# Two pipelined attentions: ScalarE's fp16 copies of the divided sums move two to three steps later

### Which function is being tuned?

```python
h = concat([tokens(x), txt], axis=1)                     # 16 images x 164 rows x 256
h = h + attn0(layernorm(h)); h = h + ffn0(layernorm(h))
h = h + attn1(layernorm(h)); h = h + ffn1(layernorm(h))

def attn0(x):                                            # attn1: its own norm and projections,
    q, k, v = split(x @ w_qkv)                           # scores clipped to -10..10, out * 0.1 + x
    q, k = layernorm(q), layernorm(k)                    # per head of 16
    att = softmax(q @ k.T / sqrt(16))                    # 16 heads
    out = att @ v                                        # the weighted sums
    return out @ w_proj
```

### What does the change do?

ScalarE's high copies (`high_out`) of parts 0, 1, 2 go from steps 15, 23, 31 to 15 + LAG, 23 + LAG and, for part 2, to step LAG - 1 of the next tile; part 3 goes from step 5 + LAG to 7 + LAG of the next tile. That is steps 17, 25, 1, 9 in the first attention and 18, 26, 2, 10 in the second. GpSimd's low part 2 moves with it, from the end of a tile's program to the next tile's, and the last tile's part 2 goes into the feed-forward stage behind.

```diff
@@ act_step
-                if i and g == 5 + self.LAG:
+                if i and g == self.LAG - 1:
+                    self.high_out(act, l, 2)
+                if i and g == 7 + self.LAG:
                     self.high_out(act, l, 3)
...
-                if g in (15, 23, 31):
-                    self.high_out(act, i, (g - 15) // 8)
+                if g in (15 + self.LAG, 23 + self.LAG):
+                    self.high_out(act, i, (g - 15 - self.LAG) // 8)
@@ pool_tile (first attention)
                 if i:
+                    self.low_out(p, l, 2)
                     self.low_out(p, l, 3)
...
                     self.ln.steps(p, l)
-                self.low_out(p, i, 2)
@@ scalar, first slot of each feed-forward (att0 and att1 alike)
                         if (i, m) == (0, 0):
+                            att0.high_out(act, LAST, 2)
                             att0.far_halves(act, LAST, 3)
@@ gpsimd, second slot of each feed-forward (att0 and att1 alike)
                             att0.ln.pool_lo(p, LAST - 1)
+                            att0.low_out(p, LAST, 2)
@@ gpsimd, tile 0 of the second attention
                         att1.low_qk(p, 2, range(4))
-                        att1.low_out(p, 0, 2)
```

More of the change, by code:

```diff
@@ L1926, in _ @@
                         if (i, m) == (0, 0):
+                            att1.high_out(act, LAST, 2)
                             att1.far_halves(act, LAST, 3)
@@ L2097, in _ @@
                             att1.ln.pool_lo(p, LAST - 1)
+                            att1.low_out(p, LAST, 2)
                         if (i, m) == (0, 2):
```

### What did one profiled run look like?

One profiled execution on the slowest core, in us unless ns is written; L12 is line 12 of the kernel. 1 busy time (PEld: TensorE's weight loads), 2 busy tenths in 40 slices (PEclk: granted clock), 3 DMA queues, 4 the chain that ended last, 5 costly groups with the idle time before them and its releaser, 6 DMA issues.

```text
span 924.0 us, 17960 instructions
## 1 busy us (share of the span) xinstructions
PE 754.3 (82%) x6360; PEld 438.9 (48%) x6360; DVE 648.2 (70%) x1537; ACT 515.4 (56%) x1095; POOL 379.2 (41%) x612
## 2 busy tenths in 40 slices
PE   1855889888898888787988997777787978798996
PEld 1643655454554544333655763343344434345664
DVE  8974675858667685843676577788888888867443
ACT  2556446646564655454444564566677766554553
POOL 7313123464553543214363473223334432354653
PEclk9979688998989988777998998799999998769998
DMA  9005333142140403000000047054145423000111
GB/s 260 2 1 102 45 105 75 31 91 55 22 75 2 75 8 69 1 2 1 1 1 1 15 89 164 1 104 74 37 68 89 68 52 44 1 1 17 30 30 45
DMA packets 64857, 45.12 MB, mean 49 GB/s; under 512 B 9600, under 2 KB 63456, under 8 KB 64768
## 3 DMA queue, kind: packets, MB, share of 16 engines
q1 hardware_dynamic: 64768, 43.97, 23.8%
HBM read 30.34 MB, written 13.43 MB: 47 GB/s over the span
## 4 chain that ended last, share of the span: by engine, by line
PE 41%; DVE 24%; issue 13%; ACT 9%; POOL 5%; SPq 1%; DMA 1%; POOLq 0%; DVEq 0%; ACTq 0%
PE bank L902 6%; PE bank L887 5%; DVE pr L1082 5%; POOL r L1709 4%; PE bank L1407 4%; PE bank L847 4%; DVE rden L1093 4%; PE bank L813 4%; PE bank L867 4%; PE bank L923 3%; DVE nd L1090 3%; DVE rown L1099 2%; PE bank L249 2%; PE bank L1422 2%; PE bank L832 2%
## 5 line engine op out<-in xcount | busy, mean ns | idle before, releaser
L887 PE MATMUL bank<-qs,ks 114*128 114x328 f16 (+1 forms) x512 | 158.2, 336 | 32.6 <-ACT pr L978 19.3
L1056 DVE TENSOR_REDUCE mx<-bank 82x3 f32<-82x492 f32 (+1 forms) x192 | 113.5, 606 | 52.2 <-PE bank L847 51.1
L902 PE MATMUL bank<-pr,vp 82*32 82x164 f32 x2048 | 138.9, 348 | 12.7 <-ACT pr L981 12.4
L978 ACT ACTIVATE pr<-bank 82x328 f32<-82x328 f32 x256 | 107.0, 436 | 54.9 <-PE bank L887 53.1
L1082 DVE TENSOR_SCALAR pr<-bank 82x328 f32<-82x328 f32 x256 | 113.5, 483 | 20.7 <-PE bank L887 19.9
L1137 POOL TENSOR_TENSOR ol<-on,oh 128x164 f16<-128x164 f32 x64 | 31.8, 497 | 194.8 <-ACT oh L1015 194.8
L981 ACT ACTIVATE pr<-pr 82x1312 f32<-82x1312 f32 x64 | 82.9, 1296 | 35.3 <-DVE pr L1082 34.9
L847 PE MATMUL bank<-ks,qs 112*128 112x164 f16 x512 | 76.7, 262 | 21.7 <-DVE mx L1056 20.1
L887 PEld LDWEIGHTS bank<-qs,ks 114*128 114x128 f16 (+1 forms) x512 | 49.1, 102 | 90.8 <-ACT pr L978 32.3
L902 PEld LDWEIGHTS bank<-pr,vp 82*32 82x32 f32 x2048 | 43.2, 115 | 85.6 <-issue 52.2
L1015 ACT ACTIVATE oh<-on 128x164 f16<-128x164 f32 x64 | 21.7, 339 | 106.6 <-DVE on L1103 106.6
(11 more groups left out here) (227 smaller groups left out, 1624.8 us busy)
## 6 DMA issues: line engine op xcount, KB each, us to landing
qs<-bounce SPq DMA_DIRECT2D x112, 82.0 KB, 3.2
ks<-bounce SPq DMA_DIRECT2D x112, 82.0 KB, 4.1
bounce<-qkh SPq DMA_DIRECT2D x32, 164.0 KB, 2.3
bounce<-qkl SPq DMA_DIRECT2D x32, 164.0 KB, 2.8
out<-r SPq DMA_DIRECT2D x8, 320.0 KB
r<-in_txt SPq DMA_DIRECT2D x4, 512.0 KB, 9.9
r<-in_L_ffn_w SPq DMA_DIRECT2D x2, 1024.0 KB, 7.9
xs<-in_x SPq DMA_DIRECT2D x3, 576.0 KB, 6.8
```

The costliest lines, as they stand in the source:

```text
L887: pe.matmul(self.expb[g % self.ER][:, 0:T].rearrange("p (h q) -> p h q", h=2), ks_flat[par][0:self.KX, k0:k0 + P], qs_pair[par][0:self.KX, ...
L902: m = pe.matmul(self.avb[c][32 * jj:32 * jj + 32, hh * S:(hh + 1) * S], vp[par][:, bb, kt, c * JJ + jj, hh, :], pr[:, t % PR, jj, hh * S:( ...
L978: act.activation(pr[:, t % PR, jj, :], self.expb[g % self.ER][0:SH, 0:T], ACT.Exp, scale=DH ** -0.5).then_inc(s["ex"], 1)
L1056: v.tensor_reduce(mx[:, bb, qt, 8 * hh + p0:8 * hh + p0 + n], self.maxb[u % 2][0:SH, 0:n * S].rearrange("p (h k) -> p h k", h=n), AX.X, AL ...
```

### How fast was the old version?

| what | value |
|---|---|
| three runs | 923.92, 925.12, 929.41 us |
| profiled execution: time / span | 925.71 us / 924.0 us |
| granted TensorE clock, mean | 0.897 |
| busy: PE / VectorE / ScalarE / GpSimd | 754.3 / 648.2 / 515.4 / 379.2 us |
| share of busy: PE / VectorE / ScalarE / GpSimd | 82% / 70% / 56% / 41% |

### What happened to the run time?

New time over old: 0.9958, so close to no change.

The changed kernel takes 922.0 us (median of 20 runs, 914.34 to 925.28), the kernel before 924.52 us beside it (20 runs, 920.23 to 929.41). The ratio is 0.9958, 95% interval 0.994 to 0.9977: a gain of 0.4%, clear of noise. Of the mean times (924.74 and 920.84 us) that is 3.9 us, about half of the 8 us that were forecast; the two medians lie only 2.5 us apart. The profiled execution has a span of 919.3 us at a granted clock of 0.918, the one before 924.0 us at 0.897. This pair does not show the gain by itself: of the 4.7 us between the spans, two stages outside the attentions give 5.2 us, at a higher granted clock (ahead of the first attention 111.0 to 108.5 us, clock 0.85 to 0.91; the first feed-forward 140.4 to 137.7 us, clock 0.95 to 0.98). The first attention is 2.8 us shorter, and the second attention and the rest are 3.3 us longer.

A forecast was written before the change was run, and what follows sets the result against it. TensorE sets the pace of the first attention and shares it with VectorE in the second; ceiling 30.8 us, 3.3%. Terms: 925 - 6 - 4 + 2 = 917 us, with 8 chances in 10 for 906 to 925 us.

The forecast's parts named there:

- Saved in the first attention, 6 us: First attention: TensorE's 19.1 us wait for exponentials behind blocked copies shrinks, VectorE's maxima taking over most places; 6 us saved.
- Saved in the second attention, 4 us: Second attention: 4 us saved of the 11.7 us that exponentials queued behind blocked copies held the weighted sums.
- named the clips: Second attention: much of ScalarE's lateness is that of the clips behind the same division, so only 4 of 11.7 us count.
- a third of the wait: Both attentions: about a third of the 30.8 us ceiling is won, in the second attention 4 of 11.7 us.
- nearly all of ScalarE's waits to vanish: ScalarE's idle time at the copies, 63.9 us first attention and 37.5 us second, nearly all vanishes with divisions two steps old.
- Lost to the later low halves, 2 us: Part 3 now comes at step 9 or 10, the output projection asks for it at step 12; 2 us lost.
- The named way to a slower kernel: Second attention: step 10 copy behind q/k copy, projection at step 12 waits 1.5 us in seven tiles; kernel about 932 us.

### Why the forecast had the right direction and a gain two to three times the measured one

The forecast was 917 us from 925 us: 6 us saved in the first attention, 4 us in the second, 2 us lost to the later low halves. The change gave 922.0 us against 924.52 us, ratio 0.9958 (0.994 to 0.9977), which is 3.9 us of the means. That 922.0 us lies in the forecast's range of 906 to 925 us proves little, as the range also holds the 924.52 us of the kernel before, and two of the three terms were wrong.

**The main cause of the small gain.** In the first attention the change takes 6.9 us off TensorE's wait for ScalarE's exponentials (19.3 to 12.4 us) and adds 8.5 us of another wait (1.5 to 10.0 us); in the second attention it wins nothing. The new wait is for the keys of the next tile, which the DMA queue writes to DRAM (the bounce) and reads back in a stacked order (the stacks). It was shown by removal: with GpSimd's q/k low halves put ahead of the output's low half of part 1, on top of the change, it fell to 4.5 us, no other wait of TensorE grew by more than 0.9 us, and the kernel took 0.9915 (0.9883 to 0.9947) of the time before. The same reorder on the kernel before gave 1.0031 (1.0002 to 1.006), so it is no gain of its own.

**Saved in the first attention, 6 us: the size of the wait right, the place half right.** The wait for exponentials fell by 6.9 us. The forecast expected that gain to be what is left after the waits for VectorE's maxima take over most of the places. In fact the places with maxima had never been ScalarE's: at part 0 TensorE waited 1.66 us for them before and 1.67 us after, and over the stage 14.3 and 14.2 us. The gain that the forecast looked for sits at part 2, at the end of the tile, where no maxima are due and division, copy, exponential and scores made one chain. With that one copy moved, the wait for exponentials was 12.9 us and the ratio 0.9948 (0.9918 to 0.9978); with the other three moved it was 17.9 us and the ratio 0.9977 (0.9938 to 1.0016).

**Saved in the second attention, 4 us: wrong, it is nothing.** With the change there alone the ratio was 1.0025 (0.9998 to 1.0052), and over the stage TensorE's wait for exponentials was 12.4 us before and 11.9 us after. ScalarE's idle time ahead of the copies did fall, 39.1 to 18.2 us, but the next exponential waits for the clipped scores that VectorE makes behind the same division: at one place in the kernel before, ScalarE stood 1.62 us for the division and then 0.55 us for the clips, after the change 1.29 and 0.88 us, and the last four exponentials of the tile kept their distances to 0.01 us. The forecast named the clips and still took a third of the wait as won. It also expected nearly all of ScalarE's waits to vanish, and in the second attention 16 of 30 remained. The order of the program suggests why: an exponential comes there only every fourth step, so ScalarE can run ahead and reach a copy two or three steps later in its program while VectorE still divides. This was not tested.

**Lost to the later low halves, 2 us: the wrong consumer and too small.** The forecast looked at the output projection. TensorE's wait there for the output's low halves was 0.5 us over the second attention, and for the last tile of the first attention it grew from 2.9 to 3.5 us, 1.1 us together. The cost was the 8.5 us of waits for the stacked keys, and two things make it. First, the copy of part 1 now stands ahead of the q/k low halves on GpSimd, so that these and the bounce come late. Before, the stacks were issued 0.10 us after TensorE started the last scores out of the buffers that they overwrite; in the changed kernel the queue waited for the bounce instead (2.2 us in five waits). The reorder took 5.5 us off TensorE's wait, of which the queue's own wait for the bounce accounts for 1.5 us (2.2 to 0.7). Second, the tile itself is shorter: TensorE reaches the next maxima 2 us sooner (25.4 us after the resumption at part 0, 27.4 us before), and the keys had landed only some 1 us before their use. With part 2 alone moved, where the queue never waited for the bounce, the keys still cost 4.3 us. The named way to a slower kernel, the projection waiting 1.5 us per tile, did not happen.

**What stays open.** The waits alone, 6.9 us less and 8.5 us more, do not give a gain. In three profiles whose granted clock was 0.91 or 0.92 over the first attention, that stage took 307.7 us with the attention as before, 308.8 us with the change in it and 301.6 us with the change and the reorder, and TensorE was idle for 46.7, 46.7 and 38.9 us of it. These stages, one profile each, show the reorder's gain and none of the change alone. The runs say the same: the change in the first attention alone gave 1.0001 (0.9974 to 1.0029), in the second alone 1.0025, and the two do not add up to the 0.9958 of the whole.

Part of that may be clock. Over 35 runs of the kernel before, the mean granted clock ran from 0.888 to 0.922 and the time fell by about 4 us for each 0.01. Compared at equal clock by such a straight line through the runs of the kernels measured beside one another, an estimate, the change in the first attention alone is 0.4 us slower than before, part 2 alone 2.8 us faster and change plus reorder 5.7 us faster, each within some 1.2 us. The clock of a kernel can itself follow from its waits, so this is no clean split, and the share of the clock in the 0.4% stays open. The 4.5 us of waits for keys that the reorder leaves do not ask for an earlier bounce, as there the last scores release the stacks again in nearly every tile; nothing was tried against them.

### What carries over to other kernels?

Before a wait is counted as a gain, ask what the engine behind it waits for next: in the second attention the following exponential waited for the same VectorE, and removing 21 us of ScalarE's idle time won nothing. When a copy moves later, list what stands behind it in the order of the engine that consumes it, not only the reader of its data; here an output's low half held up the q/k low halves and with them a DMA chain. A chain of transfers that just arrives in time has next to no wait in the profile (1.5 us here) and still bounds the next gain: compare its landing with the reader's step after the shortening, and look for what releases it.

### What did the runs show of the hardware?

The granted clock of the first attention's stage lay between 0.88 and 0.92 from one profile to the next, and TensorE's busy time for the same work with it: 268.9 us at 0.88 and 261.0 us at 0.91 with that attention unchanged. That is 8 us of busy time, and 3.8 us of the stage's length (311.5 and 307.7 us), as much as the whole effect studied here, so 12 to 20 runs of each kernel were needed to see it.
